# Scatters of token rows in an expert layer: three rotating semaphores in place of one stop per stream

## The edit

The scatters of all streams are numbered 0 to 11 (j). Before, each stream's four raised one semaphore, and a stream's first scatter waited until the four of the stream before had landed. Now scatter j raises semaphore j modulo 3, and from the fourth on each scatter waits until scatter j - 3 has landed. SyncE's first load of rows waits for the same twelve landings as before, read from three semaphores.

```diff
+SPREADS = 3
@@
-        spread_in = [sem(f"spread_in{s}") for s in range(NG)]
+        spread_in = [sem(f"spread_in{k}") for k in range(SPREADS)]
@@ GpSimd, step "spread"
                         pool.wait_ge(normed_done, NORM_N[(11, s)])
-                        if s > 0:
-
-                            pool.wait_ge(spread_in[s - 1], 4 * 16)
                         for u in (2 * s, 2 * s + 1):
                             for k in range(2):
                                 j = 2 * u + k
+                                if j >= SPREADS:
+
+                                    pool.wait_ge(spread_in[j % SPREADS], 16 * (j // SPREADS))
                                 nc.gpsimd.indirect_dma_start(
                                     xs[:, :], IndirectOffsetOnAxis(ap=slot_i[:, j:j + 1], axis=0),
-                                    rows_out[:, u, :], None).then_inc(spread_in[s], 16)
+                                    rows_out[:, u, :], None).then_inc(spread_in[j % SPREADS], 16)
@@ SyncE, step "rows", t == 0
                             sp.wait_ge(ctx_normed, NS)
-                            for s in range(NG):
-                                sp.wait_ge(spread_in[s], 4 * 16)
+                            for k in range(SPREADS):
+                                sp.wait_ge(spread_in[k], 16 * (4 * NG // SPREADS))
```

## The computation

```python
h = _ln(x, ln_g, ln_b)
logits = h @ rw.T + rb
vals, idx = jax.lax.top_k(logits, 2)
gates = jax.nn.softmax(vals, axis=-1)
hf = h.reshape(N, 128)
h1 = gelu(einsum('nd,efd->enf', hf, fc1_w) + fc1_b[:, None, :], approximate=False)   # 512 wide
eo = einsum('enf,edf->end', h1, fc2_w) + fc2_b[:, None, :]
gathered = eo[idx.reshape(N, 2), arange(N)[:, None], :]
mixed = (gathered * gates.reshape(N, 2)[..., None]).sum(axis=1)
return x + mixed.reshape(x.shape)
```

## Where the time went without the edit

| | us |
|---|---|
| time, median of 3 runs | 586.46 (585.92 to 594.3) |
| time of the profiled execution | 589.14 |
| its span on core 0, the slowest | 587.3 |
| spans of cores 1 to 7 | 580.8, 579.3, 581.1, 583.1, 581.2, 583.7, 583.9 |
| first scatter to last scatter, starts, core 0 | 492.9 to 513.1 |
| first turn of a row tile, core 0 / core 1 | 517.6 / 513.2 |
| TensorE busy, core 0, over the whole span | 536.1 (91%) |
| TensorE busy from 510 to 515 and from 515 to 520, core 0 | 3.22 and 1.53 of 5.00 |
| granted clock of TensorE, core 0, from 515 to 520 and from 520 to 525 | 0.63 and 0.68 |
| the same, core 1 | 1.00 and 1.00 |

### Its profile

One profiled execution on the slowest core, in us unless ns is written; L12 is line 12 of the kernel. 1 busy time (PEld: TensorE's weight loads), 2 busy tenths in 40 slices (PEclk: granted clock), 3 DMA queues, 4 the chain that ended last, 5 costly groups with the idle time before them and its releaser, 6 DMA issues. The chain is left out here.

```text
span 587.3 us, 18827 instructions; the slowest of 8 cores (579.3 to 587.3 us)
## 1 busy us (share of the span) xinstructions
PE 536.1 (91%) x7449; PEld 413.5 (70%) x7456; DVE 435.3 (74%) x1081; ACT 336.5 (57%) x703; POOL 245.9 (42%) x354
## 2 busy tenths in 40 slices
PE   3879888999999999999998999899989988969987
PEld 2556556686878788787796767778766776847666
DVE  2988888878877966877747898976788998325553
ACT  1467676554535335363353656778988865436543
POOL 0244556522110310230669884758544544503330
PEclk9999999999999999999999999999999999979999
DMA  6453002000002000000000321200000000112103
GB/s 151 141 128 146 11 29 92 2 3 2 2 2 64 2 2 2 3 2 2 2 2 8 138 74 42 100 25 3 2 3 2 3 3 20 34 38 56 51 28 100
DMA packets 12230, 22.33 MB, mean 38 GB/s; under 512 B 2616, under 2 KB 9152, under 8 KB 11440
## 3 DMA queue, kind: packets, MB, share of 16 engines
q1 hardware_dynamic: 11152, 19.05, 11.4%
q0 software_dynamic: 992, 2.06, 1.1%
HBM read 18.52 MB, written 3.88 MB: 38 GB/s over the span
## 5 line engine op out<-in xcount | busy, mean ns | idle before, releaser
L1697 POOL TENSOR_SCALAR rstd<-stat 128x2 f32<-128x2 f32 x52 | 11.8, 228 | 218.9 <-DVE stat L1274 218.2
L1144 ACT ACTIVATE pT<-work 128x512 f32<-128x512 f32 x128 | 69.1, 597 | 54.0 <-PE work L864 53.3
L1409 DVE TENSOR_REDUCE top<-sc 128x16 f32<-128x1024 f32 x64 | 76.4, 1217 | 8.8 <-PE sc L842 5.7
L1422 DVE TENSOR_TENSOR probs<-sc,top 128x1024 f32<-128x1024 f32 x64 | 77.4, 1215 | 3.4 <-PE work L864 2.9
L1135 ACT ACTIVATE probs<-probs 128x1024 f32<-128x1024 f32 x64 | 66.9, 1055 | 13.0 <-DVE probs L1422 12.6
L864 PE MATMUL work<-const,probs 128*128 128x128 f32 x512 | 68.7, 279 | 4.6 <-ACT probs L1135 4.2
L1721 POOL TENSOR_SCALAR rows_out<-raw,stat,rstd 128x128 f32<-128x128 f32 x88 | 70.2, 807 | 2.4
L864 PEld LDWEIGHTS work<-const,probs 128*128 128x128 f32 x512 | 56.9, 142 | 11.9 <-ACT probs L1135 6.5
L757 PE MATMUL work<-hT,w_sb 128*128 128x256 f32 x192 | 48.2, 383 | 0.0
L1325 DVE TENSOR_SCALAR keys<-work,col 128x256 f32<-128x256 f32 x64 | 30.7, 483 | 22.9 <-PE work L757 22.8
L931 PE MATMUL work<-w_sb,attT 128*128 128x128 f32 x320 | 46.0, 283 | 0.8 <-DVE att L1455 0.3
(11 more groups left out here) (192 smaller groups left out, 1152.5 us busy)
## 6 DMA issues: line engine op xcount, KB each, us to landing
w_sb<-weights SPq DMA_DIRECT2D x9, 512.0 KB, 3.6
w_sb<-weights SPq DMA_DIRECT2D x2, 1024.0 KB, 8.1
w_sb<-weights SPq DMA_DIRECT2D x1, 2048.0 KB, 8.1
row<-rows SPq DMA_DIRECT2D x1, 1344.0 KB, 13.9
w_sb<-weights SPq DMA_DIRECT2D x1, 1280.0 KB, 5.4
xs<-no_rows SPq DMA_DIRECT2D x4, 315.9 KB, 3.7
c_tok<-xs SPq DMA_DIRECT2D x19, 66.5 KB
probs<-ys SPq DMA_DIRECT2D x3, 256.0 KB, 3.1
```

What stands on the lines that cost most here:

```text
L1144: nc.scalar.activation(pT[:, u % 2, 4 * half:4 * half + 4, :], bank, ACT.Copy)\
L1409: nc.vector.tensor_reduce(top[:, u % 2, :].rearrange("p (g j) -> p g j", g=RG), shift_operands(u)[0], X_AXIS, ALU.max).then_inc(max_done, 1)
L1422: nc.vector.tensor_tensor(probs4, S4, top4, ALU.subtract).then_inc(scores_read, 1)
```

## Measured

Change in run time: +1.1%.

The kernel with the change took 592.97 us (median of 4 runs, 590.99 to 612.17), the kernel before 586.19 us beside it. The ratio is 1.0107, with a 95% interval from 1.0075 to 1.0139: slower by about 1%, where 581.0 us and a gain had been forecast. All ratios leave out executions in a slower state of the chip, such as that of 612.17 us, in which one die showed a granted clock of about 0.94 in place of 0.99. Die 0 is cores 0 to 3, die 1 cores 4 to 7.

What follows compares the result with a forecast made beforehand. Core 0, the slowest, was bound by GpSimd's scatter string, the last landing and the first load. Rows at about 513.5 us in place of 518.1, and core 0 ending at about 581.3, gave 581.0 us, range 578.8 to 585.2.

Steps and rivals of the forecast that it cites:

- The string gets shorter: GpSimd's twelve scatters: without the two stops, 14 us, with restarts 15 to 16, in place of 20.2.
- The waits for the third last: GpSimd before each scatter from the fourth: mostly over when reached, costing at most a 0.71 us restart in place of 0.30.
- Rows come at about 513.5 us, and TensorE no longer waits for them: Core 0's first row tile: last load released 4 to 5 us earlier, rows there at about 513.5 us, not 518.1.
- TensorE's other work ends at 513.2 us, so the slowest core stays near 581: Core 0 before its first row tile: other work ends at 513.2 us, so nearly all the earlier release helps, no more.
- Core 1 of the kernel before shows no wait on a load and so gives the floor: Second leg: core 1 begins its turns at 513.2 us without load waits and ends at 580.8; core 0 would reach 581.3.
- core 1's 67.6 us: Core 1's time from first turn to end, in the kernel before; core 0 needs 69.7 us from 517.6.
- The strongest way to the slower side is that landings grow to 4.5 us: Scatters overlapping without a break: 2.1 us each, string 23 us, rows 3 us later, 589.5 us; slower by over 2%: 0.02.
- The clock: Core 0 after its 4.4 us TensorE gap: clock falls to 0.63; with no gap it would end about 6 us earlier.

Runs made afterwards that it cites:

- one in 1.4 to 1.6 us: The change with two rotating semaphores in place of three, each scatter waiting for the second last to land: 587.12 us, ratio 1.0028 (0.9991 to 1.0065).

## Looking back

### Why the prediction was wrong

**The main cause.** Taking out the two stops (the waits for all earlier landings) makes GpSimd scatter without a break, one scatter about every 1.25 us. On the four cores of one die (die 1, cores 4 to 7) the semaphore updates of TensorE then come late while the string runs, by 9.2 to 10.4 us for four of them on core 5. VectorE and ScalarE wait for matmuls that are long done, TensorE waits for them, and the dense work that should run beside the scatters stands still, for 8.0 us at a stretch on core 5 and in pieces of up to 4.9 us on the three others. From the first scatter to the first row tile these four cores take 29.6 to 32.3 us; before the change, waits for the loads included, all eight took 23.2 to 24.8, and the four cores of die 0 now take 20.3 to 21.7. The slowest core is on die 1, so the kernel takes 592.97 us in place of 586.19, ratio 1.0107 (1.0075 to 1.0139). That the missing stops do this is shown from both sides. With the stops taken out alone, and no rotation, the ratio was 1.0105; with the rotation kept and the stops put back, it was 1.0004. With no stops but a filler operation of GpSimd between the scatters, one scatter in 2.0 us, no wait of any core names a held update, and the dense work beside the scatters took 20.3 to 21.9 us from the first scatter on, its undisturbed length. With no stops and half of the bytes in every scatter the waits were as long as with whole rows (11.1 us of ScalarE).

**"The string gets shorter": right.** 14 us, with restarts 15 to 16, were forecast in place of 20.2; it takes 14.0 to 14.7 us. The waits for the third last were to be nearly free, and cost 1.0 us at most on any core and nothing on core 5.

**Rows come at about 513.5 us, and TensorE no longer waits for them: right in kind.** On every core of the changed kernel the first row tile is turned without a wait on a load. On die 1 this is no merit of the change, since TensorE itself comes late.

**TensorE's other work ends at 513.2 us, so the slowest core stays near 581: wrong, and the step that failed.** It took the dense work beside the scatters as fixed, and gave no price to what closer scatters do to it. From the first scatter to its end, that work took 20.3 us on core 0 before (492.9 to 513.2). On die 0 of the changed kernel it takes 20.3 to 21.8 us, and there the forecast nearly came about: the slowest of its cores ends at 580.4 us, and the time of an execution is 1.8 us more than its slowest core's span. On die 1 it takes 29.7 to 32.3 us. Core 5 comes to its first row tile at 520.8 us and ends at 588.5. Core 0, at 508.2 us and 573.8, looks better than it is: it began its scatters at 487.9 us in this execution and at 492.9 in the one before, so about 5 us of its gain are not the change's, which touches nothing ahead of the first scatter.

**Core 1 of the kernel before shows no wait on a load and so gives the floor: the false reading beneath that step.** Core 1 was the wrong yardstick. It began its scatters 3.9 us before core 0, and still its dense work ended at the same 513.2 us, 24.2 us after its first scatter, because its own updates were held for a little; the waits of its VectorE and ScalarE from 485 to 520 us say so, had they been read beside those of TensorE. Its scatters, and these waits (total us, times, longest us):

```profile
L1759 POOL DMA_INDIRECT xs<-rows_out,slot_i x12: 952/958/1213, 489.0 to 507.0; - x12
...
DVE raw L1680 <- remote: 1.2, 1, 1.2
...
ACT hid_late L1199 <- remote: 1.0, 1, 1.0
```

Core 3 was the same (24.3 us); the six other cores took 20.3 to 21.8. These 2 to 4 us were the small form of what a string without a stop made into 10. A gain of 5 us was there to be had, but for all cores together only if the updates pass: the median core of die 0 fell from about 581 us to 576 or 577. From the first tile to the end the forecast lent core 1's 67.6 us to core 0; on die 0 after the change it took 65.7 to 66.2 us.

**The strongest way to the slower side is that landings grow to 4.5 us: wrong.** Each scatter would then have waited for its third last. Such waits came to 1.0 us at most on any core, and to nothing on core 5. The slower side came by a way on which no wait of GpSimd or of the loads is seen: the harm is done to engines that have no part in the scatters.

**The clock: right in its mechanism, with the other sign.** A gap was expected to vanish and the clock to come back. On die 0 it did (0.999 on core 0 over the whole span, 0.991 before). On core 5 of die 1 a new gap of 8.0 us came earlier, and the granted clock fell to 0.67 and then to 0.50, its lower level of 1.2 GHz. So the hold cost more than its own length: the stretch up to the first tile grew to 32.0 us, where the cores of die 0 need 20.3 to 21.7.

What stays open is why closeness does it. The Trainium skill, in "DMA: Bandwidth & Descriptors", section "Why a DMA increments its semaphore by 16 and not by 1", says that for a DMA that GpSimd issues all 16 engines post a +1 each. The trace agrees: on core 0 each of the scatters that land from 496 to 502 us leaves 15 or 16 records on its semaphore. Twelve scatters make 192 such updates in some 16 us, and it would fit that they crowd out those of TensorE. But scatters with fewer completions were not tried, so the completions were not parted from the descriptors that GpSimd writes, nor from the row writes themselves.

Nor is it known why only one die is hit. It was die 1 in every traced run after the change, on two chips; in the traced run of the kernel before, it was cores 1 and 3 of die 0 that had the small holds.

The recorder itself is a rival that was not ruled out. All times here come from executions that the profiler recorded. In every trace the four cores of one die have fewer records of semaphore updates than the others, and every hold lies on such a die: 4,178 to 4,209 on die 1 of the changed kernel, 4,236 to 4,249 on die 0 of the kernel before, about 4,615 on the cores of the other die. Lost records alone do not make a hold, for with one scatter in 2.0 us die 1 also has only 4,260 to 4,286 and nothing is held. But recording may be what makes the updates late, and then the loss would be smaller or absent in an execution that nobody records. No run here shows which.

The Trainium skill, in "Perfetto Trace Analysis", section "Tensor Engine Instruction (MATMUL, LD_WEIGHTS)", sets the moment when an update is visible to all engines behind the one when TensorE's output is acknowledged and the update pushed, and calls the end of a matmul an estimate. The trace has neither of the two moments by itself: it shows 10 us between the modelled end and the record, where an undisturbed core has 0.01 us, and not on which side of the push they lie.

### What to carry to other kernels

A wait that looks like pure loss on the issuing engine may be the pause in which other engines' semaphore updates get through. Before taking all such waits out of a string of scatters, look at what runs beside them, and try taking out some (one stop in the middle of the twelve gave 583.87 us, ratio 0.9967 with an interval of 0.9944 to 0.9991, the best kernel of this study). Where a row names an unknown or remote releaser on a kernel that exchanges nothing, compare the end of the instruction that raises the semaphore with the time of its update; a gap of microseconds is a late update, not work. Take a core as the floor for others only after its waits on every engine have been read, not those of the busiest engine alone. And compare cores by stretches from an event of their own, such as the first scatter, and not by times of day.

### What the runs showed of the hardware

Under the recording profiler, beside scatters of 128 rows at one in about 1.25 us, semaphore updates of TensorE came 9.2 to 10.4 us after their matmuls on a core of one die, and 0.01 to 0.02 us after them on a core of the other, in the same execution. An update of VectorE on the same disturbed core let TensorE go on 0.12 us later. At one scatter in 2.0 us there was no hold on any core; at one in 1.4 to 1.6 us the dense work of die 1 took 21.8 to 24.8 us from the first scatter, where 20.3 to 21.8 is undisturbed and 29.7 to 32.3 was reached without any wait. Halving the bytes of each scatter changed nothing. Landings were not slowed by the missing breaks: no scatter on core 5 had to wait for its third last. The cores of the die that is hit also lose records of semaphore updates, some 9% of them in the changed kernel.
